# Routing one-hots: differences formed by GpSimd in bf16, compared with zero by VectorE behind the next tile's group choice

### Which function is being tuned?

```python
idx, w = _router(x)                       # 6 experts of each token
e_flat = idx.reshape(-1)
oh = jax.nn.one_hot(e_flat, E)            # E = 64
pos = ((jnp.cumsum(oh, axis=0) - oh) * oh).sum(-1).astype(jnp.int32)
keep = pos < CAP                          # CAP = 128
slot = jnp.where(keep, pos, CAP)
xd = jnp.zeros((E, CAP + 1, D)).at[e_flat, slot].set(x[tok])
h = relu2(jnp.einsum('ecd,eid->eci', xd, w1))
yd = jnp.einsum('eci,edi->ecd', h, w2)
shared = relu2(x @ shared_up.T) @ shared_down.T
```

### What was edited?

`hots(r)` compared the numbers 0 to 63 with each token's expert numbers and the places with its place, both as f32 broadcasts on VectorE, into bf16. Now VectorE copies expert numbers and places to f32 at the end of `counted(r)`; GpSimd (`apart(r)`) subtracts them from the numbers and from the places, into the same bf16 buffers; and VectorE compares these differences with zero in `hots(r)`, which now stands behind `groups_picked(r + 1)` for tiles 0 to 6. Two semaphores of the router's loads become one.

```diff
@@ -238,8 +239,9 @@
         code = group_top.rearrange("p (s g) w -> p s (g w)", s=ST)
         code_top = carve(ST, 8)
         code_i = carve(ST, 8, dt=I32)
-        expert_i = carve(ST, 8, dt=I32)
-        place_64_i = carve(ST, 8, dt=I32)
+        codes_i = carve(2, ST, 8, dt=I32)
+        expert_i, place_64_i = codes_i[:, 0, :, :], codes_i[:, 1, :, :]
+        codes_f = carve(2, ST, 8)
         token_f, blank, token_list = (scratch[:, 640 + n * E:640 + (n + 1) * E] for n in range(3))
         flat_run_max = run_max[:, :, :].rearrange("p a b -> p (a b)")
         state_flat = state[:, :, :, :].rearrange("p a b c -> p (a b c)")
...
@@ -1743,6 +1745,22 @@
                 add_prev(tau, CK - 1)
                 if has(tau, 1) and not first(tau): ln3_inv_std(tau - 1)
 
+            def apart(r):
+
+                pool.wait_ge(S["route_step"], ROUTE_STEPS * (r + 1))
+                if first(r):
+                    pool.wait_ge(S["out_used"], CK * NT)
+                    pool.wait_ge(S["numbers_ready"], 8)
+                else:
+                    pool.wait_ge(S["tabled"], r)
+                expert_f, place_64_f = codes_f[:, 0, :, 0:TOPK], codes_f[:, 1, :, 0:TOPK]
+                pool.tensor_tensor(at_place, place_64.rearrange("p (o u c) -> p o u c", o=1, u=1).to_broadcast([P, ST, TOPK, CAP]),
+                                   place_64_f.rearrange("p s (k o) -> p s k o", o=1).to_broadcast([P, ST, TOPK, CAP]),
+                                   ALU.subtract).then_inc(S["apart_ready"], 1)
+                pool.tensor_tensor(hot[:, :, :, 1, :], number.rearrange("p (o u e) -> p o u e", o=1, u=1).to_broadcast([P, ST, TOPK, E]),
+                                   expert_f.rearrange("p s (k o) -> p s k o", o=1).to_broadcast([P, ST, TOPK, E]),
+                                   ALU.subtract).then_inc(S["apart_ready"], 1)
+
             def passage():
                 add_prev(7, 0)
                 add_prev(7, 1)
...
@@ -1753,8 +1771,11 @@
                 ln2_inv_std(7)
                 scale_and_offset(3, NT - 2)
                 add_residual(7)
+                apart(0)
                 sd_rest(1)
                 scale_and_offset(3, NT - 1)
+                for r in range(1, NT):
+                    apart(r)
 
             periods(period)
             passage()
...
@@ -2186,28 +2207,22 @@
                 settled()
                 step(dve.tensor_scalar(expert_i, code_i, E - 1, None, ALU.bitwise_and))
                 step(dve.tensor_scalar(place_64_i, code_i, -E, None, ALU.bitwise_and))
+                settled()
+                if not first(r):
+                    dve.wait_ge(S["apart_ready"], 2 * r)
+                step(dve.tensor_copy(codes_f.rearrange("p a s k -> p (a s k)"), codes_i.rearrange("p a s k -> p (a s k)")))
                 assert steps["done"] == COUNTED, steps
 
             def hots(r):
 
-                at_step(r, COUNTED)
-                settled()
-                if first(r):
-                    dve.wait_ge(S["out_used"], CK * NT)
-                else:
-                    dve.wait_ge(S["tabled"], r)
                 chosen, q = (hot[:, :, :, w, :] for w in (0, 1))
-                step(dve.tensor_tensor(q, over(number.rearrange("p (o u e) -> p o u e", o=1, u=1), [ST, TOPK, E]),
-                                       over(expert_i[:, :, 0:TOPK].rearrange("p s (k o) -> p s k o", o=1), [ST, TOPK, E]), ALU.is_equal))
-                dve.tensor_tensor(at_place, over(place_64.rearrange("p (o u c) -> p o u c", o=1, u=1), [ST, TOPK, CAP]),
-                                  over(place_64_i[:, :, 0:TOPK].rearrange("p s (k o) -> p s k o", o=1), [ST, TOPK, CAP]),
-                                  ALU.is_equal).then_inc(S["hots_ready"], 1)
-                settled()
-                dve.tensor_scalar(chosen, q, token, None, ALU.mult).then_inc(S["hots_ready"], 1)
+                dve.wait_ge(S["apart_ready"], 2 * r + 1)
+                dve.tensor_scalar(at_place, at_place, 0.0, None, ALU.is_equal).then_inc(S["hots_ready"], 1)
+                dve.wait_ge(S["apart_ready"], 2 * r + 2)
+                dve.tensor_scalar(chosen, q, 0.0, token, ALU.is_equal, ALU.mult).then_inc(S["hots_ready"], 1)
                 dve.wait_ge(S["hots_ready"], 6 * r + 2)
                 for s in range(ST):
-                    dve.tensor_scalar(q[:, s, :, :], q[:, s, :, :], float(ST * r + s + 1), None, ALU.mult).then_inc(S["hots_ready"], 1)
-                assert steps["done"] == STEPS, steps
+                    dve.tensor_scalar(q[:, s, :, :], q[:, s, :, :], 0.0, float(ST * r + s + 1), ALU.is_equal, ALU.mult).then_inc(S["hots_ready"], 1)
 
             def list_tokens():
 
...
@@ -2407,7 +2422,6 @@
                 experts_chosen(0)
                 counted(0, route_bank)
                 squared(0, 1)
-                hots(0)
                 group_scores(1)
                 s_rest(0, 1)
                 group_tops(1, 0, 1)
...
@@ -2415,6 +2429,7 @@
                 group_tops(1, 2, 3)
                 ln3(NT - 1)
                 groups_picked(1)
+                hots(0)
                 group_experts(1)
                 s_rest(0, 2)
                 experts_chosen(1)
...
@@ -2423,13 +2438,13 @@
                 squared(0, 4)
                 s_rest(0, 3)
                 s_rest(0, 4)
-                hots(1)
                 group_scores(2)
                 squared(0, 5)
                 group_tops(2, 0, 1)
                 group_tops(2, 2, 3)
                 squared(0, 6)
                 groups_picked(2)
+                hots(1)
                 s_rest(0, 5)
                 s_rest(0, 6)
                 group_experts(2)
...
@@ -2441,12 +2456,12 @@
                 h_rest(1, 1)
                 h_rest(1, 2)
                 h_rest(1, 3)
-                hots(2)
                 group_scores(3)
                 group_tops(3, 0, 1)
                 group_tops(3, 2, 3)
                 squared(1, 0)
                 groups_picked(3)
+                hots(2)
                 squared(1, 1)
                 group_experts(3)
                 s_rest(1, 0)
...
```

More of the change, by code:

```diff
@@ L33 @@
 LOWEST = 3e38
+ROUTE_STEPS = 68
 ROUTED = 3
@@ L134, in sandwich @@
         blank_stored
-        raw_loaded0 raw_loaded1 raw_loaded2 raw_loaded3 ffn_hi ffn_split s_loaded ht_stored sd_negated sd_rest0 sd_rest1 sd_split gate_loaded bias_loaded
+        raw_loaded0 raw_loaded1 raw_loaded2 raw_loaded3 ffn_hi ffn_split s_loaded ht_stored sd_negated sd_rest0 sd_rest1 sd_split router_loaded
         numbers_ready blank_and_causal_ready seen_ready
         h_loaded h_chunk_turned h_copied h_hi_ready h_lo_ready up_done relu_ready square_ready s_hi_ready s_lo_ready down_done
-        yout_ready ysh_stored logits_done sigmoided scores_turned score_ready sel_ready pos_ready placed route_step gates_ready gates_stored hots_ready tabled table_ready
+        yout_ready ysh_stored logits_done sigmoided scores_turned score_ready sel_ready pos_ready placed route_step gates_ready gates_stored apart_ready hots_ready tabled table_ready
         gather_index scatter_index xd_turned xdT_ready e_up e_relu e_hi_ready e_square e_lo_ready w2_hi_ready w2_lo_ready e_down e_gated added
@@ L346, in _ @@
             sp.dma_start(xin[:, :, :], x_by_tile[1]).then_inc(S["x_loaded"], 16)
-            sp.dma_start(flat(gate_w), t["gate"]).then_inc(S["gate_loaded"], 16)
-            sp.dma_start(bias_row, t["e_bias"].to_broadcast([P, E])).then_inc(S["bias_loaded"], 16)
+            sp.dma_start(flat(gate_w), t["gate"]).then_inc(S["router_loaded"], 16)
+            sp.dma_start(bias_row, t["e_bias"].to_broadcast([P, E])).then_inc(S["router_loaded"], 16)
             def load_x(tau):
@@ L555, in logits @@
                 if first(k):
-                    pe.wait_ge(S["gate_loaded"], 16)
+                    pe.wait_ge(S["router_loaded"], 32)
                 for ck in range(CK):
@@ L2073, in h_rest @@
                 dve.tensor_tensor(hT_lo[:, c, :], whole_h(k)[:, c, :], hT_hi[:, c, :].bitcast(F32), ALU.subtract).then_inc(S["h_lo_ready"], 1)
-            GROUPED, PICKED, CHOSEN, COUNTED, STEPS = 43, 54, 58, 67, 68
+            GROUPED, PICKED, CHOSEN, COUNTED, STEPS = 43, 54, 58, ROUTE_STEPS, ROUTE_STEPS
             steps = {"base": 0, "done": 0}
@@ L2099, in group_scores @@
                 if first(r):
-                    dve.wait_ge(S["bias_loaded"], 16)
+                    dve.wait_ge(S["router_loaded"], 32)
                     dve.memset(group_needle, LOWEST).then_inc(S["numbers_ready"], 1)
@@ L2457, in passage @@
                 s_rest(1, 2)
-                hots(3)
                 group_scores(4)
@@ L2463, in passage @@
                 groups_picked(4)
+                hots(3)
                 group_experts(4)
@@ L2469, in passage @@
                 counted(4, route_bank)
-                hots(4)
                 squared(1, 5)
@@ L2478, in passage @@
                 groups_picked(5)
+                hots(4)
                 h_rest(2, 0)
@@ L2489, in passage @@
```

(4 more changed lines are left out.)

### What did one profiled run look like?

The page is one execution under the profiler, slowest core; times in us unless marked ns, Lnnn a source line. Parts: engine busy times, 40 slices in busy tenths (PEclk is TensorE's granted clock), DMA queues, the critical chain, the costliest instruction groups (busy, mean ns, idle before and its releaser), DMA issues.

```text
span 1177.0 us, 16362 instructions
## 1 busy us (share of the span) xinstructions
PE 1088.5 (92%) x5208; PEld 801.3 (68%) x5208; DVE 833.5 (71%) x1951; ACT 738.6 (63%) x1285; POOL 349.2 (30%) x326
## 2 busy tenths in 40 slices
PE   5989999999999967989999999999999999999953
PEld 3556657475655723767887788888888888888831
DVE  4699999999999977988989744544454454445274
ACT  2676989989899896742242355655565565556243
POOL 2021332323242212200000135443444444443255
PEclk9999999999999988999999999999999999999977
DMA  8423355563636557983342369999999899897698
GB/s 318 178 65 76 59 136 132 135 144 72 143 76 122 115 154 211 247 319 120 111 148 77 111 191 257 247 273 262 249 257 274 259 251 272 246 244 199 158 329 326
DMA packets 89766, 222.53 MB, mean 189 GB/s; under 512 B 11344, under 2 KB 11472, under 8 KB 87248
## 3 DMA queue, kind: packets, MB, share of 16 engines
q1 hardware_dynamic: 60720, 156.98, 37.8%
q0 software_dynamic: 28960, 64.50, 29.4%
HBM read 145.93 MB, written 59.28 MB: 174 GB/s over the span
## 4 chain that ended last, share of the span: by engine, by line
PE 41%; DMA 12%; DVE 3%; issue 3%; ACT 1%; POOL 1%; POOLq 0%; SPq 0%; DVEq 0%
DMA ysh<-k_sb,mixf 9%; PE bank L906 7%; PE bank L717 4%; PE bank L719 4%; PE bank L718 4%; PE bank L735 4%; PE bank L736 4%; PE bank L737 4%; PE bank L921 2%; PE bank L922 2%; PE bank L923 2%; PE bank L895 2%; DMA xnd<-ysh 2%; PE bank L559 1%; DVE stats L2615 1%
## 5 line engine op out<-in xcount | busy, mean ns | idle before, releaser
L1791 POOL DMA_INDIRECT ysh<-k_sb,mixf x64 | 119.7, 1871 | 176.6 <-DMA ysh<-k_sb,mixf 96.4
L648 PE MATMUL bank<-mix_ring,weights 128*128 128x512 f32 x288 | 126.0, 593 | 1.9 <-DVE mix_ring L1903 1.9
L666 PE MATMUL bank<-weights,rw 128*128 128x512 f32 x256 | 117.3, 612 | 8.9 <-ACT sr L1023 5.2
L1767 POOL DMA_INDIRECT xres<-h,mixf x48 | 49.6, 1033 | 227.8 <-DVE mixf L2534 218.0
L1274 ACT ACTIVATE k_sb<-bank 128x512 f32<-128x512 f32 x64 | 38.2, 597 | 120.2 <-PE bank L719 120.2
L2548 DVE TENSOR_TENSOR run_max<-run_max 128x256 f32<-128x256 f32 x64 | 27.2, 426 | 119.8 <-ACT e_split L1581 119.8
L717 PE MATMUL bank<-h_high,ffn_w 128*128 128x512 f32 x256 | 103.2, 403 | 2.7 <-ACT k_sb L1274 1.4
L735 PE MATMUL bank<-ffn_w,s_split 128*128 128x512 f32 x256 | 102.8, 402 | 0.0
L736 PE MATMUL bank<-ffn_w,s_split 128*128 128x512 f32 x256 | 101.2, 395 | 0.0
L648 PEld LDWEIGHTS bank<-mix_ring,weights 128*128 128x128 f32 x288 | 54.5, 190 | 68.0 <-issue 63.3
L737 PE MATMUL bank<-ffn_w,s_split 128*128 128x512 f32 x256 | 100.8, 394 | 0.0
(11 more groups left out here) (257 smaller groups left out, 2732.4 us busy)
## 6 DMA issues: line engine op xcount, KB each, us to landing
wkv<-in_w SPq DMA_DIRECT2D x96, 512.0 KB, 5.1
state<-in_w SPq DMA_DIRECT2D x32, 512.0 KB, 5.0
wkv<-recur POOLq DMA_DIRECT2D x62, 256.0 KB, 4.0
h<-xres SPq DMA_DIRECT2D x8, 1024.0 KB, 4.4
xin<-h SPq DMA_DIRECT2D x8, 1024.0 KB, 7.9
xin<-in_x SPq DMA_DIRECT2D x7, 1024.0 KB, 10.7
xres<-in_x POOLq DMA_DIRECT2D x7, 1024.0 KB, 12.9
x<-xres SPq DMA_DIRECT2D x7, 1024.0 KB, 5.8
```

Of the source, the lines that this page charges most:

```text
L648: mm = pe.matmul(bank[:, d, :], W(j)[:, ck, d * P:(d + 1) * P], mix_slot(4 * j + ck), start=(ck == 0), stop=(ck == CK - 1))
L666: mm = pe.matmul(odd[:, s, :], rw[:, ck, s * P:(s + 1) * P], W(3)[:, ck, :], start=(ck == 0), stop=(ck == CK - 1))
L1791: pool.indirect_dma_start(t["ysh"], bass.IndirectOffsetOnAxis(ap=scatter_token[:, e % IB:e % IB + 1], axis=0), e_out[q], None, compute_op= ...
```

### How fast was the old version?

| | |
|---|---|
| median of 3 runs | 1176.29 us (1174.88 to 1180.71) |
| profiled execution, span | 1177.0 us |
| TensorE busy | 1088.5 us (92%) |
| VectorE busy | 833.5 us (71%) |
| ScalarE busy | 738.6 us (63%) |
| GpSimd busy | 349.2 us (30%) |
| mean granted TensorE clock | 0.977 |

### What was predicted before the run?

The prediction took VectorE and TensorE as both full during routing; VectorE's 40 to 61 us of net loss, partly hidden by some 11 us idle, moved the end out by 30 to 50 us, to 1214 us (1188 to 1232).

### Did it help?

New time over old: 1.048, so slower.

| | before | after |
|---|---|---|
| median | 1175.59 us (1174.75 to 1180.71, 4 runs) | 1233.65 us (1227.79 to 1239.42, 4 runs) |
| ratio | | 1.048, 95% interval 1.044 to 1.053 |
| profiled execution: span, TensorE clock | 1177.0 us, 0.977 | 1226.0 us, 0.957 |
| first gather of the expert stage begins | 669.65 us | 720.50 us |
| TensorE / VectorE / GpSimd busy | 1088.5 / 833.5 / 349.2 us | 1101.8 / 858.3 / 426.5 us |

The kernel is 58 us slower by the medians and 49 us by the profiled executions. The first gather, with which the routing stage ends, begins 51 us later; from there to the end it is 507 us before and 506 us after. So all that was lost was lost in the stage that the change touches.

The account below looks back on a forecast made before the run.

Parts of the forecast that it names:

- one stretch: 478 to 665 us, tiles routed beside the shared expert's matmuls: VectorE busy 18.78 of 20 us, TensorE 19.93, both full.
- the 11 us: VectorE's 6% of idle time while tiles are routed, some 11 us, which may hide part of its 40 to 61 us.
- What VectorE is relieved of: Per tile, broadcast compares of 3.35 and 1.75 us go, a 1.2 us compare and 0.2 us copy come: 3.7 us freed.
- What GpSimd takes: Both subtractions per tile, scaled from a 512-element addition of 1.26 us: 7.6 and 3.8 us, 11.3 us in all.
- The exclusion: GpSimd and VectorE each wait for the other's whole instruction; VectorE's two-input operations stand for most of 11.3 us per tile.
- The maxima: VectorE operations behind each tile's places, about 2.5 us a tile, the only ones able to run beside GpSimd's subtractions.
- VectorE's net loss: While tiles are routed, VectorE gets 5 to 7.6 us longer per tile, 40 to 61 us over eight.
- the end moves out by 30 to 50 us: The kernel's end comes 30 to 50 us later, from VectorE's 40 to 61 us, partly hidden by some 11 us idle.
- rival case: No exclusion for long broadcast subtractions; 3.7 us freed per tile shortens TensorE's waits for expert choice: 1168 us; faster has chance 0.10.

### Why the prediction named the cause and missed the size

**The outcome and its cause.** The changed kernel took 1233.65 us against 1175.59, 4.8% more; 1214 us was forecast, in a range of 1188 to 1232. The main cause is that GpSimd's subtractions and VectorE's operations with two inputs in SBUF keep each other out for whole operations. With the subtractions replaced by fills of similar length that read nothing, and all else left (its one-hots are empty, so it is read only up to the first gather), the end of the routing stage came back from 720.5 to 679.4 us, 41 of the 51 us lost. The other 10 us go with the order: VectorE makes a tile's one-hots behind the next tile's group choice, and TensorE stands for them. With TensorE's table products moved back too, the stage ended at 668.7 us, against 669.65 before.

**Which engines bound the stage.** The prediction took VectorE and TensorE as both full, with 18.8 and 19.9 us busy of 20 in one stretch. Over the whole stage before, VectorE was idle 22 us of 197, twice the 11 us that the forecast took from this stretch. VectorE was then treated as if it stayed full, so that only its own sum counted. It didn't: VectorE's idle time in the stage went from 22 to 51 us, and TensorE's from 13 to 51. Two engines that feed each other in a fixed order lose time in turn, and the sum of one of them isn't the time of the stage.

**What VectorE is relieved of.** Forecast 3.7 us per tile, measured 3.95: the compares of 3.35 and 1.75 us are gone, a copy of 0.20 is new, and the compare of 3072 bf16 differences took 0.95 us, not the 1.2 of doubling the smaller one. This term was right.

**What GpSimd takes.** Forecast 11.3 us per tile by scaling its 512-element f32 addition, measured 8.9 (5.71 and 3.15). This term was a quarter too large. A broadcast subtraction into bf16 costs less per element: from the shortest one of each size, 5.33 and 2.77 us with only the engine changed, it is (5.33 - 2.77) / 1536 = 1.7 ns, where the addition takes 1.26 / 512 = 2.5 ns all in.

**The exclusion.** The forecast read it from additions at the end of the kernel, where a VectorE addition took 1.75 us instead of 0.73 when it began inside a GpSimd one. The one of 0.73 us was taken as running beside a GpSimd addition; it met only the last 0.18 us of that one (1167.70 + 1.26 = 1168.96, against a start at 1168.78), so it is no case of running beside. The exclusion itself carried over to a GpSimd operation four to five times as long: 5.82 us for a VectorE operation of 0.68. The maxima, which the forecast let run beside GpSimd, never stood beside a subtraction in the changed kernel: VectorE's program puts two-input operations first. The Trainium skill (SBUF — State Buffer, SBUF: two separate sides) calls the shared ports an exclusive lock and not a bandwidth split. By that rule smaller operations must cost less, and they did: with the subtractions in four pieces each the kernel took 1204.8 us, although GpSimd's busy time per tile rose to 11.1 us.

**VectorE's net loss.** Forecast 5 to 7.6 us per tile, measured 3.0: VectorE's operations grew by 6.9 us in all, less 3.95 of relief. With these terms the forecast's own sum gives 24 us less the 11 of idle time, 13 us, and a time of 1189 us.

**The step that failed.** The forecast worked out "the end moves out by 30 to 50 us" from VectorE's own sum alone. It had no term for the two engines waiting for each other, none for the new place of the one-hots, and none for the clock. It spoke of TensorE's waits only in its rival case, as growing shorter, and never asked where TensorE wants the one-hots. The runs showed these in its place: TensorE stood 19.7 us for remainders that GpSimd had held up, and 24.7 us ahead of its table products, where it had stood 0.5 before. In the stage the granted clock was 0.90 instead of 0.98, and TensorE's busy time was 14.8 us longer for the same matmuls. Moving the one-hots with the old compares, and GpSimd left out, cost 35 us by itself (1210.3 us).

Moving the work to GpSimd with the one-hots left at their old place took 1222.35 us. That lies inside the stated range, but by luck: the sum with the terms as measured in the changed kernel gives 13 us where 47 were lost, and an oversized GpSimd term stood in for the missing waits and clock. The new order adds 11 us to that, which puts the changed kernel at 1233.65 us, 1.65 us above the range.

**What stays open.** The shares of the two causes depend on what is taken away first: alone they cost 35 us (order) and 47 us (engine), together 58. One reason is known: with the one-hots at the old place VectorE waited 15.9 us openly for GpSimd's differences, which it doesn't at the new one. The fills were 8.3 us per tile, not 8.9, so a little of the 41 us may be their being shorter; and they still held up a one-input compare (1.29 us in the mean, not 0.95), so a little of the other 10 us may be exclusion. Each end of the stage is from one execution, and the runs of one kernel differ by 6 to 16 us. How much of the clock's part belongs to either cause wasn't tried.

### What carries over to other kernels?

An idle GpSimd isn't free help beside a busy VectorE. Look at what VectorE runs in that stretch: if its operations have two SBUF inputs, charge it the length of every GpSimd operation that reads SBUF and starts ahead of them, and keep such operations short if they must be there. Cut into pieces, the same work still cost 29 us here, so the better question is whether it belongs on GpSimd at all. When work moves down one engine's order, look for its consumer in the other engines' orders and move that too, or the wait lands there.

### What did the runs show of the hardware?

- The exclusion goes both ways. A subtraction that began while a two-input operation of VectorE ran took 5.71 us; the one that met none took 5.33, in the kernel with only the engine changed:

```profile
604.89 5.33 POOL L1757 TENSOR_TENSOR rw<-mixf,xnd 128x3072 bf16<-128x3072 f32 x1 [16.69 <-DVE xnd L2213]
```

- The exclusion also reaches VectorE's one-input bf16 compare. In the kernel with only the engine changed it took 3.51 us instead of 0.95, starting 0.07 us behind GpSimd's second subtraction; it ended 0.81 us behind that one's end:

```profile
642.02 2.77 POOL L1760 TENSOR_TENSOR state<-mixf,xnd 128x1536 bf16<-128x1536 f32 x1
642.09 3.51 DVE L2220 TENSOR_SCALAR rw<-rw 128x3072 bf16<-128x3072 bf16 x1 [5.23 <-POOL rw L1757]
```

- A fill on GpSimd doesn't keep two-input operations of VectorE out (0.68 us beside it), but the one-input bf16 compare took up to 2.10 us beside fills:

```profile
666.02 2.10 DVE L2219 TENSOR_SCALAR rw<-rw 128x3072 bf16<-128x3072 bf16 x1 [1.80 <-POOL rw L1761]
665.93 1.38 POOL L1759 MEMSET state<- 128x1536 bf16 x1
667.37 2.07 POOL L1761 MEMSET state<- 128x1536 bf16 x1
```

- VectorE's maxima ran at full pace beside subtractions (32 in 2.52 us with the subtractions in pieces, and 32 in 2.52 us in the kernel before).
- TensorE's granted clock followed its waits: 0.98 over a stage in which it was idle 6% of the time, 0.90 where it was idle 20%. These are means of a stretch between its two levels, 1.2 and 2.4 GHz. The 24 table products of a tile show both in the changed kernel's timeline, 2.74 us behind a wait of 8.11 us and 1.51 us where TensorE came from its matmuls without one:

```profile
656.68 2.74 PE L593 MATMUL bank<-state,rw 128*128 128x128 bf16 x24 [8.11 <-DVE state L2225]
...
712.01 1.51 PE L593 MATMUL bank<-state,rw 128*128 128x128 bf16 x24
```

The windows view gives the granted clock of both, 0.50 and 1.00 (the number behind the last count):

```profile
656.60:659.50 2.90, 2.82 (x26) 2.63 (x28) 2.54 (x16) 0.00 (x0) 0.00 (x0) 0.50 0.00 0
712.00:713.60 1.60, 1.60 (x26) 1.59 (x26) 0.00 (x0) 1.39 (x3) 0.00 (x0) 1.00 0.00 0
```
